# Layer-1 attention of a two-layer model: key and value loads in four buffers, token scatters behind the last product

## The chip, the cores and the metric

The kernel runs on one core of a Trainium2 chip. Such a core has five engines with queues of their own: TensorE (PE, matrix products), VectorE (DVE), ScalarE (ACT), GpSimd (POOL) and SyncE (SP, which here only issues DMAs). They meet at semaphores. The metric is the time of one execution on the device, in microseconds (us), taken as the median of a few runs.

## The reference

A batch of 16 sequences of 512 tokens with 128 features passes through two layers. Each adds an attention and a second branch to its input, both reading the layer-normed input:

```
xn = layernorm(x);  x = x + attn0(xn) + recurrent0(xn)
xn = layernorm(x);  x = x + attn1(xn) + experts1(xn)
```

The change touches attn1 and the first step of experts1. In attn1 the first axis (16) plays the sequence and the second (512) the batch; with 16 heads of 8 features:

```
q, k, v = split(xn @ in_proj.T + bias);  q = q * 8 ** -0.5
scores = q . k + q . rel_k[clip(s - t, -16, 16) + 16]
probs  = softmax(scores)
attn   = probs . v + probs . rel_v[same index]
out    = attn @ out_w.T + out_b
```

experts1 sends each of the 8192 token rows to one of 8 experts, the one with the highest router logit, and adds `down(silu(gate(x)) * up(x))` of that expert.

## The kernel before

The second layer begins with a stage that norms the input and writes q, k and v to a DRAM tensor `qkv1` and the router logits to `LOG`. Then comes the block that the change edits, from 1162.7 to about 1813 us of the span, and after it the experts' block.

The attention block works in 16 rounds (NCH = 16), one for each group of 128 batch positions and four heads. A round has four parts q = 0..3 (four query positions each), so that part k = 4n + q is the q-th of round n. The steps of a part, with their lines:

- ScalarE, `shifted_keys` (L988): seven activations add the relative-position rows to the keys `KG` and write `KP` (three buffers).
- GpSimd (L963): one product `PRD = QR * KP` over 2048 elements a partition (three buffers).
- TensorE, `scores` (L1136): sums of the products over the features, into PSUM.

Then for the whole round:

- VectorE, `maxima`: reduce (L1073), transpose (L1074), reduce (L1075), copy (L1077), transpose (L1080), which give the negated maxima `M3`.
- TensorE (L1177): adds them to the scores; ScalarE (L1009): the exponential; TensorE (L1187): its sums; VectorE: reciprocal (L1107) and normalization (L1116).

And again for each part:

- TensorE, `spread` (L1148): copies the probabilities to every feature; VectorE, `values` (L1094, seven instructions): (V + relative row) times probability, with V in `VS1`; TensorE, `sums` (L1159): sums over the keys.

The order on each engine is written out by hand and software-pipelined: in iteration n TensorE makes the denominators of round n, the scores of round n+1 and the values' sums of round n-1; VectorE does `maxima(n)`, then `values(n - 1, ..)`; ScalarE shifts keys up to part 1 of round n+2. In four of the iterations (`tail`: 5, 9, 13 and 17) TensorE also applies the output projection (L1199) and VectorE adds it to the residual (L1112).

What feeds them stands on two queues. SP loads, for each round, four pieces each of keys, queries and values; `QR`, `KG` and `VS1` have two buffers each. Its loop waits for the last product of round n (`prod_done`), loads keys and queries of round n+2, waits for the last values of round n (`pv1_done`), and loads the values of round n+2. GpSimd issues, behind the four products of each round, four of the 64 indirect DMAs (L968) that scatter the normed token rows `HX` to `sorted_x` in expert order; the first of them waits for the positions, which VectorE computes between L1033 and L1061 while round 0 runs. The block ends for all engines together, after all scatters have landed; then the experts' block loads its weights (L1259) and the sorted rows.

Of the kernel before, what the change touches and what calls it, by code (L numbers as in the profile page):

```python
# [15 lines left out]
P = 128  # L16
B = 16
S = 512
D = 128
NST = S // P  # L20
# [3 lines left out]
NG = NH // HG  # L24
# [6 lines left out]
NTILE = B * NST  # L31
# [73 lines left out]
def program(nc, a, out):  # L105
    with ExitStack() as ctx:
        def sem(name):
            return ctx.enter_context(nc.semaphore(name))
# [746 lines left out]
        def rsb(shape, dt=F32):  # L855
            rsb.n += 1
            return sb(pd, f"r{rsb.n}", shape, dt)[:]
# [15 lines left out]
        NCH = NST * NG  # L873
        NM1 = 19
        carved[0] = 0
        QR, KG, VS1 = carve([P, 2, B, P]), carve([P, 2, 4, P]), carve([P, 2, 4, P])
        KP, PRD = carve([P, 3, 4, 4, P]), carve([P, 3, 4, 4, P])
        PP, PR2 = carve([P, 2, 2, 4, P]), carve([P, 2, 4, 4, P])
        AT = rsb([P, NG, 4, P])
        sel = rsb([P, 4 * HG])  # L880
        ONEQ, DENM, ONEV, BS1 = rsb([P, 2, 2 * 4 * HG]), rsb([P, P]), rsb([P, 32]), rsb([P, 2, P])
        NAT = rsb([P, 2, P])
# [6 lines left out]
        psRank, psTot = (psPB[:, n, :].rearrange("p (j e) -> p j e", e=NE) for n in range(2))  # L889
        psTR = psO1  # L890

        qk1_in, v1_in = [sem("qk1_in0"), sem("qk1_in1")], [sem("v1_in0"), sem("v1_in1")]
        g_in, d_const, bs_ps, d_chain = sem("g_in"), sem("d_const"), sem("bs_ps"), sem("d_chain")
        kp_ready, prod_done, qk1_done, negmax_ready, sub_done, exp1_done = (sem(n) for n in (
            "kp_ready", "prod_done", "qk1_done", "negmax_ready", "sub_done", "exp1_done"))
# [13 lines left out]
        with nc.Block() as block:  # L909
            @block.sync  # L910
            def _(sp):
                def load_qk(n):
                    bq, g, s = n // NG, n % NG, n % 2
                    for c in range(4):
                        sp.dma_start(KG[32 * c:32 * c + 32, s], qkv1[1, bq, 32 * g:32 * g + 32, 4 * c:4 * c + 4, :])\
                          .then_inc(qk1_in[s], 16)
                    for c in range(4):
                        sp.dma_start(QR[32 * c:32 * c + 32, s], qkv1[0, bq, 32 * g:32 * g + 32, :, :]).then_inc(qk1_in[s], 16)

                def load_v(n):  # L920
                    bq, g, s = n // NG, n % NG, n % 2
                    for c in range(4):
                        sp.dma_start(VS1[32 * c:32 * c + 32, s], qkv1[2, bq, 32 * g:32 * g + 32, 4 * c:4 * c + 4, :])\
                          .then_inc(v1_in[s], 16)
                for c in range(4):
                    sp.dma_start(RKC[32 * c:32 * c + 32, :], a["relk"][0:32, 4 * c + 1:4 * c + 1 + NM1]).then_inc(g_in, 16)
                load_qk(0)
                sp.dma_start(iota8, a["iota8"].to_broadcast([P, NE])).then_inc(e_const, 16)
                sp.dma_start(onesm, a["ones"]).then_inc(e_const, 16)
                sp.dma_start(before, a["before"]).then_inc(e_const, 16)  # L930
                sp.dma_start(iota64, a["iota64"].to_broadcast([P, NTILE])).then_inc(e_const, 16)
                sp.dma_start(iotab, a["iotab"].to_broadcast([P, NBLK])).then_inc(e_const, 16)
                sp.dma_start(sel, a["sel"]).then_inc(g_in, 16)
                for c in range(4):
                    for h in range(HG):
                        at = 32 * c + HD * h
                        sp.dma_start(RVC[at:at + HD, :], a["relv"][4 * c + 1:4 * c + 1 + NM1, :].rearrange("m e -> e m"), allow_slow_non_contiguous=True)\
                          .then_inc(g_in, 16)
                load_qk(1)
                load_v(0)  # L940
                for t in range(4):
                    for g in range(NG):
                        sp.dma_start(WO1[32 * t:32 * t + 32, g, :], a["out_w"][32 * g:32 * g + 32, :]).then_inc(g_in, 16)
                sp.dma_start(bout_row[:, :], a["out_b"].to_broadcast([P, D])).then_inc(g_in, 16)
                load_v(1)
                for n in range(NCH):
                    if n + 2 < NCH:
                        sp.wait_ge(prod_done, 4 * n + 4)
                        load_qk(n + 2)
                        sp.wait_ge(pv1_done, 4 * n + 4)  # L950
                        load_v(n + 2)

            @block.gpsimd
            def _(pool):
                for n in range(NCH):
                    for q in range(4):
                        k = 4 * n + q
                        if q == 0:
                            pool.wait_ge(qk1_in[n % 2], 128 * (n // 2 + 1))
                        pool.wait_ge(kp_ready, k + 1)  # L960
                        if k >= 3:
                            pool.wait_ge(qk1_done, k - 2)
                        nc.gpsimd.tensor_tensor(PRD[:, k % 3], QR[:, n % 2, 4 * q:4 * q + 4].unsqueeze(2).to_broadcast([P, 4, 4, P]),  # L963
                                                KP[:, k % 3], ALU.mult).then_inc(prod_done, 1)
                    if n == 0:
                        pool.wait_ge(pos_ready, 1)
                    for j in range(4 * n, 4 * n + 4):
                        pool.indirect_dma_start(sorted_x, bass.IndirectOffsetOnAxis(pos[:, j:j + 1], 0),  # L968
                                                HX[:, j // NST, j % NST, :], None).then_inc(scattered, 16)
                pool.wait_ge(scattered, 16 * NTILE)  # L970

            @block.scalar
            def _(act):
                act.wait_ge(g_in, 16 * (4 + 1 + 16 + 16 + 1))

                def shifted_keys(n, q):
                    if n >= NCH:
                        return
                    k = 4 * n + q
                    if q == 0:  # L980
                        act.wait_ge(qk1_in[n % 2], 128 * (n // 2 + 1))
                    if k >= 3:
                        act.wait_ge(prod_done, k - 2)
                    flat_kp = KP[:, k % 3].rearrange("p t s x -> p (t s) x")
                    for m, t0, s0, w in diagonals():
                        at = 4 * t0 + s0
                        col = m - 4 * q + 15
                        ins = nc.scalar.activation(flat_kp[:, at:at + 5 * (w - 1) + 1:5, :], KG[:, n % 2, s0:s0 + w, :],  # L988
                                                   ACT.Identity, bias=RKC[:, col:col + 1])
                    ins.then_inc(kp_ready, 1)  # L990
                for q in range(4):
                    shifted_keys(0, q)
                    if q == 1:
                        act.wait_ge(bs_ps, 1)
                        nc.scalar.copy(BS1, psTR[:, 0:2, :]).then_inc(d_const, 1)
                for q in range(2):
                    shifted_keys(1, q)
                for n in range(NCH + 2):
                    shifted_keys(n + 1, 2)
                    if n >= 2:  # L1000
                        act.wait_ge(sum_done, 4 * (n - 2) + 4)
                        if (n - 2) % NG == 0 and n - 2:
                            act.wait_ge(y1_ps, (n - 2) // NG)
                        nc.scalar.copy(AT[:, (n - 2) % NG], psO1[:, :, :]).then_inc(at_done, 1)
                    if n < NCH:
                        act.wait_ge(sub_done, n + 1)
                        if n >= 2:
                            act.wait_ge(pb_done, 4 * (n - 2) + 4)
                        nc.scalar.activation(PP[:, n % 2].rearrange("p a s x -> p (a s x)"),  # L1009
                                             psS1[:, :, :].rearrange("p a x -> p (a x)"), ACT.Exp, scale=SCALE).then_inc(exp1_done, 1)  # L1010
                    shifted_keys(n + 1, 3)
                    shifted_keys(n + 2, 0)
                    shifted_keys(n + 2, 1)

            @block.vector
            def _(dve):
# [66 lines left out]
                def values(n, q):  # L1083
                    k = 4 * n + q
                    if q == 0:
                        dve.wait_ge(v1_in[n % 2], 64 * (n // 2 + 1))
                    dve.wait_ge(pb_done, k + 1)
                    if k >= 2:
                        dve.wait_ge(sum_done, k - 1)
# [1 line left out]
                    flat_p2 = PR2[:, k % 2].rearrange("p t s x -> p (t s) x")  # L1091
                    for m, t0, s0, w in diagonals():
                        at, col = 4 * t0 + s0, m - 4 * q + 15
                        ins = nc.vector.scalar_tensor_tensor(flat_p2[:, at:at + 5 * (w - 1) + 1:5, :], VS1[:, n % 2, s0:s0 + w, :],  # L1094
                                                             RVC[:, col:col + 1], flat_pb[:, at:at + 5 * (w - 1) + 1:5, :],
                                                             ALU.add, ALU.mult)
                    ins.then_inc(pv1_done, 1)
# [373 lines left out]
```

## Time and profile before

| | us |
|---|---|
| median of 3 runs (2128.0 to 2131.76) | 2131.44 |
| the profiled execution | 2132.62 |
| its span, first to last instruction | 2130.8 |
| DVE busy in the span | 1177.6 (55%) |
| PE busy in the span | 1323.5 (62%) |
| POOL busy in the span | 592.6 (28%) |
| the 64 products of GpSimd (L963) | 289.6 |
| the 64 scatters of GpSimd (L968) | 62.5 |
| the 16 first reduces (L1073) stand from | 1227.5 to 1763.1 |

The busy shares are averages over the whole program. For this change the block of the second attention matters, about 650 of the 2131 us; within it the timeline of one round, which says what each engine did and, in square brackets, how long it had been idle before and what ended that. A wait is put down to the semaphore that came last. The granted TensorE clock of the whole execution was 0.815 of full speed.

### The profile page before, as it was taken

The numbers are of one execution on the slowest core, as the hardware profiler recorded it, in microseconds if no ns is written. First come the engines' busy times: TensorE is split into PE (matmuls) and PEld (weight loads), VectorE is DVE, ScalarE is ACT, GpSimd is POOL, SyncE is SP. The second block draws the span as 40 slices with busy tenths as digits, with TensorE's granted clock in tenths as the row PEclk, the third lists the DMA queues.
The fourth block names the chain that finished last, engine by engine and source line by source line (L and its number), as shares of the span: only waits on it lengthen the run. The fifth ranks groups of instructions, "written<-read, shape, count | busy, mean of one in ns | idle before, by whom it ended". The sixth has DMA issues, their size and how long they took to land. (4 is left out here: it accounts for less than half of the span.)

```text
span 2130.8 us, 40386 instructions
## 1 busy us (share of the span) xinstructions
PE 1323.5 (62%) x14048; PEld 723.5 (34%) x14049; DVE 1177.6 (55%) x2693; ACT 813.3 (38%) x1807; POOL 592.6 (28%) x392
## 2 busy tenths in 40 slices
PE   5776747767777677777686245463646466588820
PEld 3333323333333333333353012232323134366620
DVE  4545447767777677776464466354645446244421
ACT  2333315545555455555343432424233430244410
POOL 2343310000000000000242375655647551000046
PEclk8888768888898888998887568787888778799965
DMA  5666662332223322231134302112121210311123
GB/s 180 163 171 171 173 171 52 77 91 57 57 57 78 90 56 57 56 74 44 51 108 114 70 10 70 35 53 53 54 51 44 61 36 11 111 47 44 47 60 107
DMA packets 129628, 165.82 MB, mean 78 GB/s; under 512 B 22352, under 2 KB 111312, under 8 KB 119632
## 3 DMA queue, kind: packets, MB, share of 16 engines
q1 hardware_dynamic: 124816, 150.64, 28.5%
q0 software_dynamic: 4096, 8.40, 1.3%
q10 hardware_dynamic: 576, 4.72, 0.5%
q8 instruction: 112, 1.84, 0.4%
q14 instruction: 28, 0.23, 0.0%
HBM read 86.62 MB, written 72.35 MB: 75 GB/s over the span
## 5 line engine op out<-in xcount | busy, mean ns | idle before, releaser
L657 DVE TENSOR_REDUCE NM<-psS 128x1 f32<-128x512 f32 (+3 forms) x1024 | 429.6, 472 | 187.1 <-PE psS L579 179.4
L634 ACT ACTIVATE BIG<-psST 128x512 f32<-128x512 f32 (+1 forms) x768 | 362.1, 523 | 377.7 <-PE psST L603 375.8
L963 POOL TENSOR_TENSOR BIG<-BIG 128x2048 f32<-128x2048 f32 x64 | 289.6, 4546 | 236.1 <-issue 141.5
L988 ACT ACTIVATE BIG<-BIG,r 128x128 f32<-128x128 f32 (+3 forms) x448 | 196.2, 526 | 342.7 <-DMA BIG<-qkv 300.0
L570 PE MATMUL psS<-BIG 48*128 48x512 bf16 (+3 forms) x1024 | 164.7, 334 | 211.2 <-DMA BIG<-v_stack 101.2
L552 POOL TENSOR_TENSOR BIG<-BIG 128x128 f32<-128x128 f32 x64 | 26.1, 408 | 714.4 <-DVE BIG L675 714.4
L1094 DVE SCALAR_TENSOR_TENSOR BIG<-BIG,r,psPB 128x128 f32<-128x128 f32 (+3 forms) x448 | 197.7, 513 | 42.8 <-PE psPB L1148 39.6
L614 PE MATMUL psO<-BIG 128*32 128x512 f32 (+3 forms) x2048 | 188.8, 466 | 0.0
L1187 PE MATMUL psD<-BIG,r 128*128 128x256 f32 x128 | 55.8, 612 | 184.9 <-ACT BIG L1009 184.9
L570 PEld LDWEIGHTS psS<-BIG 48*128 48x128 bf16 x1024 | 51.5, 97 | 340.6 <-DVE NM L657 202.4
L597 PE MATMUL psST<-BIG 50*128 50x512 bf16 (+3 forms) x1024 | 154.8, 323 | 15.0 <-DMA BIG<-NP 8.8
L1388 POOL DMA_INDIRECT HX<-sorted_y,pos x64 | 60.7, 949 | 297.9 <-DMA sorted_y<-BIG 278.7
L1107 DVE RECIPROCAL psD<-psD 128x256 f32<-128x256 f32 x16 | 28.3, 1766 | 199.9 <-PE psD L1187 199.9
L1360 PE MATMUL psGU<-BIG 128*128 x288 | 106.4, 493 | 23.0 <-issue 19.2
L575 PE MATMUL psS<-BIG 64*128 64x128 bf16 x1024 | 113.7, 236 | 0.0
L1298 DVE SCALAR_TENSOR_TENSOR BIG<-BIG,psGU 128x352 f32<-128x352 f32 x72 | 37.5, 521 | 134.4 <-ACT BIG L1329 134.4
L1187 PEld LDWEIGHTS psD<-BIG,r 128*128 128x128 f32 x128 | 38.1, 312 | 207.0 <-ACT BIG L1009 198.4
L603 PEld LDWEIGHTS psST<-BIG 64*128 64x128 bf16 x2048 | 97.0, 101 | 32.6 <-issue 11.9
L603 PE MATMUL psST<-BIG 64*128 64x64 bf16 x2048 | 107.5, 197 | 0.0
L1148 PE MATMUL psPB<-BIG,r 32*128 32x512 f32 x512 | 78.1, 681 | 46.6 <-DVE BIG L1094 39.1
L579 PE MATMUL psS<-BIG 64*128 64x64 bf16 x1024 | 100.1, 201 | 0.0
L403 POOL TENSOR_TENSOR OT_all<-BIG,OT_all 128x512 bf16<-128x512 f32 x32 | 42.3, 1341 | 138.9 <-ACT OT_all L329 138.9
(156 smaller groups left out, 2293.7 us busy)
## 6 DMA issues: line engine op xcount, KB each, us to landing
v_stack<-OT_all SPq DMA_DIRECT2D x16, 1024.0 KB, 4.8
BIG<-v_stack SPq DMA_DIRECT2D x16, 1024.0 KB, 13.3
BIG<-qkv SPq DMA_DIRECT2D x64, 256.0 KB, 4.7
BIG<-q_stack SPq DMA_DIRECT2D x32, 384.0 KB, 6.3
BIG<-k_stack SPq DMA_DIRECT2D x32, 384.0 KB, 10.0
qkv<-BIG SPq DMA_DIRECT2D x48, 256.0 KB, 2.4
BIG<-qkv SPq DMA_DIRECT2D x128, 64.0 KB, 2.1
q_stack<-OT_all SPq DMA_DIRECT2D x32, 192.0 KB, 2.8
```

The source lines that it names most:

```text
L570: nc.tensor.matmul(psS[:, (2 * u + ab) % 3, c0:c1], QS[r, s, 2 * g + hp, qb * P:(qb + 1) * P], KS[r, s, 2 * g + hp, 0:(qb + 1) * P], start ...
L575: nc.tensor.matmul(psS[:, (2 * u + ab) % 3, c1 - P:c1], EM[r, 0, :], EM[r, 2, :], start=False, stop=False)
L579: ins = nc.tensor.matmul(psS[:, (2 * u + ab) % 3, c1 - 64:c1], EM[r, 1, :], EM[r, 3, 64:P], start=False, stop=True)
L597: nc.tensor.matmul(psST[:, (2 * v + ab) % 3, c0:c1], KS[r, s, 2 * g + hp, kb * P:(kb + 1) * P], QS[r, s, 2 * g + hp, q0:S], start=True, st ...
L603: ins = nc.tensor.matmul(psST[:, (2 * v + ab) % 3, c0 + 64 * half:c0 + 64 * half + 64], EM[r, 2 + half, :], EM[r, 0, 0:64], start=False, s ...
L614: ins = nc.tensor.matmul(psO[GW * h:GW * (h + 1), q0:S], VG[:, s, kb, HG * g + h, :], PR[:, (v - 1 + h // 2) % PRING, h % 2, c0:c1], start ...
L634: nc.scalar.activation(PR[:, v % PRING, ab, 0:w], psST[:, (2 * v + ab) % 3, 0:w], ACT.Exp)\
L657: ins = nc.vector.tensor_reduce(NM[:, g % 2, n:n + 1], psS[:, (2 * u + ab) % 3, c0:c0 + (qb + 1) * P], AX.X, ALU.max, negate=True)
L963: nc.gpsimd.tensor_tensor(PRD[:, k % 3], QR[:, n % 2, 4 * q:4 * q + 4].unsqueeze(2).to_broadcast([P, 4, 4, P]), KP[:, k % 3], ALU.mult).th ...
L988: ins = nc.scalar.activation(flat_kp[:, at:at + 5 * (w - 1) + 1:5, :], KG[:, n % 2, s0:s0 + w, :], ACT.Identity, bias=RKC[:, col:col + 1])
L1094: ins = nc.vector.scalar_tensor_tensor(flat_p2[:, at:at + 5 * (w - 1) + 1:5, :], VS1[:, n % 2, s0:s0 + w, :], RVC[:, col:col + 1], flat_pb ...
L1360: ins = nc.tensor.matmul(psGU[:, s, c, 0:FI], XBT[:, s, :], GUWf[:, bass.ds(e * (2 * FI) + c * FI, FI)], start=True, stop=True)
```

## The change

`KG` and `VS1` get four buffers each instead of two (`VS1` moves to another part of the memory), `QR` keeps two. Keys and values of a round are loaded together by `load_kv` and share a semaphore of their buffer (`kv1_in`); queries are loaded by `load_q` (`q1_in`). At the start, keys and values of rounds 0 to 3 and queries of rounds 0 and 1 are loaded without a wait. In the loop the queries of round n+2 wait for the products of round n as before; keys and values of round n+3 wait for the values of round n-1. GpSimd's four scatters behind each round become 64 scatters behind the last product. ScalarE, VectorE and TensorE run the same instructions in the same order; only the semaphores and buffer numbers that they name differ.

```diff
-        QR, KG, VS1 = carve([P, 2, B, P]), carve([P, 2, 4, P]), carve([P, 2, 4, P])
+        QR, KG = carve([P, 2, B, P]), carve([P, 4, 4, P])
...
-        AT = rsb([P, NG, 4, P])
+        AT, VS1 = rsb([P, NG, 4, P]), rsb([P, 4, 4, P])
...
-                load_qk(1)
-                load_v(0)
+                load_kv(1)
+                load_q(1)
...
-                load_v(1)
-                for n in range(NCH):
-                    if n + 2 < NCH:
-                        sp.wait_ge(prod_done, 4 * n + 4)
-                        load_qk(n + 2)
-                        sp.wait_ge(pv1_done, 4 * n + 4)
-                        load_v(n + 2)
+                load_kv(2)
+                load_kv(3)
+                for n in range(NCH - 2):
+                    sp.wait_ge(prod_done, 4 * n + 4)
+                    load_q(n + 2)
+                    if n and n + 3 < NCH:
+                        sp.wait_ge(pv1_done, 4 * n)
+                        load_kv(n + 3)
...
-                            pool.wait_ge(qk1_in[n % 2], 128 * (n // 2 + 1))
+                            pool.wait_ge(q1_in[n % 2], 64 * (n // 2 + 1))
...
-                    if n == 0:
-                        pool.wait_ge(pos_ready, 1)
-                    for j in range(4 * n, 4 * n + 4):
-                        pool.indirect_dma_start(sorted_x, bass.IndirectOffsetOnAxis(pos[:, j:j + 1], 0),
-                                                HX[:, j // NST, j % NST, :], None).then_inc(scattered, 16)
+                pool.wait_ge(pos_ready, 1)
+                for j in range(NTILE):
+                    pool.indirect_dma_start(sorted_x, bass.IndirectOffsetOnAxis(pos[:, j:j + 1], 0),
+                                            HX[:, j // NST, j % NST, :], None).then_inc(scattered, 16)
```

GpSimd's queue from the block's start, before (L963 is the product, L968 the scatter; `[waits ..]` names semaphores):

```order
L953 UNCONDITIONAL_BRANCH [waits barrier_Pool_Activation_PE_DVE_SP_gather]
L963 TENSOR_TENSOR BIG<-BIG 128x2048 [waits kp_ready,qk1_in0]
L963 TENSOR_TENSOR BIG<-BIG 128x2048 [waits kp_ready] x2
L963 TENSOR_TENSOR BIG<-BIG 128x2048 [waits qk1_done,kp_ready]
L968 DMA sorted_x<-HX,pos 9216x128 [waits pos_ready]
L968 DMA sorted_x<-HX,pos 9216x128 x3
L963 TENSOR_TENSOR BIG<-BIG 128x2048 [waits qk1_done,kp_ready,qk1_in1]
L963 TENSOR_TENSOR BIG<-BIG 128x2048 [waits qk1_done,kp_ready] x3
```

The same queue in the changed kernel, where the product is L965 and the scatter L969, without the waits, which shortens it (L1389 are the gathers of the experts' block):

```order
L955 UNCONDITIONAL_BRANCH
L965 TENSOR_TENSOR BIG<-BIG 128x2048 x64
L969 DMA sorted_x<-HX,pos 9216x128 x64
L909 UNCONDITIONAL_BRANCH
L1381 UNCONDITIONAL_BRANCH
L1389 DMA HX<-sorted_y,pos 128x128 x64
```

Each round's products now follow the last round's directly; the wait for the positions and all 64 scatters stand behind the 64th product.

SP's queue in the loop, before, from the first load that waits (L915 keys, L918 queries, L923 values):

```order
L915 DMA BIG<-qkv 32x512 [waits prod_done]
L915 DMA BIG<-qkv 32x512 x3
L918 DMA BIG<-qkv 32x2048 x4
L923 DMA BIG<-qkv 32x512 [waits pv1_done]
L923 DMA BIG<-qkv 32x512 x3
```

And in the changed kernel (L920 keys, L923 values, L915 queries), from the last loads that wait for nothing:

```order
L920 DMA BIG<-qkv 32x512 x4
L923 DMA r<-qkv 32x512 x4
L915 DMA BIG<-qkv 32x2048 [waits prod_done]
L915 DMA BIG<-qkv 32x2048 x3
L915 DMA BIG<-qkv 32x2048 [waits prod_done]
L915 DMA BIG<-qkv 32x2048 x3
L920 DMA BIG<-qkv 32x512 [waits pv1_done]
L920 DMA BIG<-qkv 32x512 x3
L923 DMA r<-qkv 32x512 x4
```

Before, the keys of a round stood behind the wait for the values of an older one; now keys and values stand behind that wait together, for values one round older still, and the queries' loads stand between.

## Rows read from the trace of the kernel before

**Rows 1.** The page's costliest groups: the two that wait for loads.

```profile
L963 POOL TENSOR_TENSOR BIG<-BIG 128x2048 f32<-128x2048 f32 x64 | 289.6, 4546 | 236.1 <-issue 141.5
L988 ACT ACTIVATE BIG<-BIG,r 128x128 f32<-128x128 f32 (+3 forms) x448 | 196.2, 526 | 342.7 <-DMA BIG<-qkv 300.0
```

**Rows 2.** Timeline, one steady round; columns: start, duration, engine, line, tiles, count, [idle].

```profile
1433.19 1.23 DVE L1073 TENSOR_REDUCE r<-psS 128x256 f32<-128x1024 f32 x1
...
1435.57 0.29 DVE L1077 COPY r<-r 128x256 f32<-128x256 f32 x1
...
1436.86 1.82 SPq L918 DMA_DIRECT2D BIG<-qkv  x4
...
1443.88 9.12 ACT L988 ACTIVATE BIG<-BIG,r 128x128 f32<-128x128 f32 x21 [28.73 <-DMA BIG<-qkv]
1447.13 13.47 POOL L963 TENSOR_TENSOR BIG<-BIG 128x2048 f32<-128x2048 f32 x3 [10.17 <-issue]
...
1453.38 1.02 ACT L1009 ACTIVATE BIG<-psS 128x1024 f32<-128x1024 f32 x1
...
1454.45 3.52 PE L1187 MATMUL psD<-BIG,r 128*128 128x256 f32 x8 [13.94 <-ACT BIG L1009]
...
1467.55 1.22 DVE L1073 TENSOR_REDUCE r<-psS 128x256 f32<-128x1024 f32 x1
```

**Rows 3.** Timeline, round 1, which waits for no load.

```profile
1249.30 1.01 POOL L968 DMA_INDIRECT sorted_x<-HX,pos  x1 [0.17 <-issue]
...
1251.19 1.23 DVE L1073 TENSOR_REDUCE r<-psS 128x256 f32<-128x1024 f32 x1 [8.79 <-PE psS L1136]
...
1253.56 14.11 DVE L1077 COPY r<-r 128x256 f32<-128x256 f32 x1
1254.12 13.39 POOL L963 TENSOR_TENSOR BIG<-BIG 128x2048 f32<-128x2048 f32 x3
1267.70 0.45 DVE L1080 STREAM_TRANSPOSE r<-r 128x256 f32<-128x256 f32 x1
...
1268.20 3.78 PE L1177 MATMUL psS<-r,ident 128*128 128x512 f32 x4 [15.18 <-DVE r L1080]
...
1273.62 1.99 PE L1187 MATMUL psD<-BIG,r 128*128 128x256 f32 x8
...
1279.24 4.56 POOL L963 TENSOR_TENSOR BIG<-BIG 128x2048 f32<-128x2048 f32 x1 [11.73 <-PE psS L1136]
...
1285.96 1.22 DVE L1073 TENSOR_REDUCE r<-psS 128x256 f32<-128x1024 f32 x1
```

**Rows 4.** Timeline, round 0: products and router arithmetic on the vector engine.

```profile
1197.53 19.29 POOL L963 TENSOR_TENSOR BIG<-BIG 128x2048 f32<-128x2048 f32 x4 [45.52 <-ACT BIG L988]
...
1202.63 4.89 DVE L1036 TENSOR_TENSOR r<-r 128x512 f32<-128x512 f32 x1
...
1217.11 1.57 DVE L1043 TENSOR_TENSOR_SCAN r<-r 128x64 f32<-128x64 f32 x8
...
1227.52 1.20 DVE L1073 TENSOR_REDUCE r<-psS 128x256 f32<-128x1024 f32 x1
```

**Rows 5.** Timeline, the first instruction of round 5, which holds an output projection.

```profile
1391.04 1.22 DVE L1073 TENSOR_REDUCE r<-psS 128x256 f32<-128x1024 f32 x1
```

**Rows 6.** Timeline, the last round's first instruction and the next block's first load.

```profile
1763.08 1.22 DVE L1073 TENSOR_REDUCE r<-psS 128x256 f32<-128x1024 f32 x1
...
1813.21 0.35 SPq L1259 DMA_DIRECT2D BIG<-in_gate_up  x1
```

**Rows 7.** One line's instructions (L1388): the 64 gathers at the kernel's end.

```profile
L1388 POOL DMA_INDIRECT HX<-sorted_y,pos x64: 940/944/1226, 2045.0 to 2123.9; - x64
...
DMA to landing us min/median/max: 2.4/2.5/3.7
```

**Rows 8.** Windows, two stretches: length, busy PE PEld DVE ACT POOL, clock, DMA, GB/s.

```profile
1256.50:1272.50 16.00, 4.30 (x8) 1.69 (x12) 14.60 (x9) 0.48 (x1) 11.01 (x3) 0.50 0.00 0
1274.00:1286.50 12.50, 10.67 (x156) 5.44 (x158) 12.33 (x24) 2.04 (x5) 6.52 (x3) 1.00 0.02 7
```

More of the change, by code:

```diff
@@ L890, in program @@
         psTR = psO1
-        qk1_in, v1_in = [sem("qk1_in0"), sem("qk1_in1")], [sem("v1_in0"), sem("v1_in1")]
+        q1_in, kv1_in = [sem("q1_in0"), sem("q1_in1")], [sem(f"kv1_in{s}") for s in range(4)]
         g_in, d_const, bs_ps, d_chain = sem("g_in"), sem("d_const"), sem("bs_ps"), sem("d_chain")
@@ L911, in _, with load_q, load_kv @@
             def _(sp):
-                def load_qk(n):
+                def load_q(n):
                     bq, g, s = n // NG, n % NG, n % 2
                     for c in range(4):
+                        sp.dma_start(QR[32 * c:32 * c + 32, s], qkv1[0, bq, 32 * g:32 * g + 32, :, :]).then_inc(q1_in[s], 16)
+                def load_kv(n):
+                    bq, g, s = n // NG, n % NG, n % 4
+                    for c in range(4):
                         sp.dma_start(KG[32 * c:32 * c + 32, s], qkv1[1, bq, 32 * g:32 * g + 32, 4 * c:4 * c + 4, :])\
[L916 to L921, printed above, removed]
+                          .then_inc(kv1_in[s], 16)
                     for c in range(4):
                         sp.dma_start(VS1[32 * c:32 * c + 32, s], qkv1[2, bq, 32 * g:32 * g + 32, 4 * c:4 * c + 4, :])\
-                          .then_inc(v1_in[s], 16)
+                          .then_inc(kv1_in[s], 16)
                 for c in range(4):
                     sp.dma_start(RKC[32 * c:32 * c + 32, :], a["relk"][0:32, 4 * c + 1:4 * c + 1 + NM1]).then_inc(g_in, 16)
-                load_qk(0)
+                load_kv(0)
+                load_q(0)
                 sp.dma_start(iota8, a["iota8"].to_broadcast([P, NE])).then_inc(e_const, 16)
@@ L980, in shifted_keys @@
                     if q == 0:
-                        act.wait_ge(qk1_in[n % 2], 128 * (n // 2 + 1))
+                        act.wait_ge(kv1_in[n % 4], 128 * (n // 4 + 1))
                     if k >= 3:
@@ L987, in shifted_keys @@
                         col = m - 4 * q + 15
-                        ins = nc.scalar.activation(flat_kp[:, at:at + 5 * (w - 1) + 1:5, :], KG[:, n % 2, s0:s0 + w, :],
+                        ins = nc.scalar.activation(flat_kp[:, at:at + 5 * (w - 1) + 1:5, :], KG[:, n % 4, s0:s0 + w, :],
                                                    ACT.Identity, bias=RKC[:, col:col + 1])
@@ L1085, in values @@
                     if q == 0:
-                        dve.wait_ge(v1_in[n % 2], 64 * (n // 2 + 1))
+                        dve.wait_ge(kv1_in[n % 4], 128 * (n // 4 + 1))
                     dve.wait_ge(pb_done, k + 1)
@@ L1093, in values @@
                         at, col = 4 * t0 + s0, m - 4 * q + 15
[L1094 removed]
+                        ins = nc.vector.scalar_tensor_tensor(flat_p2[:, at:at + 5 * (w - 1) + 1:5, :], VS1[:, n % 4, s0:s0 + w, :],
                                                              RVC[:, col:col + 1], flat_pb[:, at:at + 5 * (w - 1) + 1:5, :],
```

## The prediction

> **What bounds the kernel now.** I read the page's costliest groups first, for who waits in the second attention and for whom; then the timeline of one of its rounds, for the order of those waits; then the one round that waited for no load; last the stage's two ends. Times below are us from the start of the span; "reduce" is the round's first DVE instruction (L1073), "copy" is L1077, "product" is L963, and rounds are numbered 0 to 15.
>
> The groups show that ScalarE's key shifts (L988) sat idle 300.0 us behind 13 waits for the q/k/v loads, and GpSimd's products another 141.5 us [rows 1]. A steady round shows where that falls: the reduce at 1433.19, the query loads issued from 1436.86, the 21 shifts at 1443.88, the exponential, which stands behind them in ScalarE's queue, at 1453.38, and TensorE's sums (L1187) at 1454.45, after 13.94 us of idle; the next reduce comes at 1467.55, so the round takes 34.36 us [rows 2]. Such rounds run from the reduce at 1285.96 to that at 1763.08: 13 rounds in 477.1 us [rows 3, 6].
>
> Round 1 waited for no load, its keys having come at the start, and yet went from 1251.19 to 1285.96: 34.8 us. There the DVE copy, 0.29 us long elsewhere [rows 2], took 14.11 us, to 1267.67, while GpSimd ran three products from 1254.12 to 1267.51 [rows 3]. This second wait is what the load wait hides today: in a steady round the copy runs at 1435.57, when GpSimd only scatters and its next products start as late as 1447.13 [rows 2].
>
> **Part one: loads ahead.** SP no longer asks for the keys behind the values of the round before. Keys and values of round n+3 follow the values of round n-1, so they are issued at about the reduce of round n+1; the key shifts that need them stand behind that round's exponential, over 14 us later. Twelve issues at 0.46 us (four took 1.81 us from 1436.86) and 7 us from the first load to the shifts [rows 2] make 12.6 us: hidden, with little to spare, and the queries have a round more. So ScalarE's 300 us of waits go. The cover is that exponential; without it about 10 us a round would come back.
>
> **Part two: no scatters between products.** GpSimd now goes from a round's fourth product straight into the next round's first three, which need only key shifts made under the old round. Late next, then, is the copy. In round 1 the fourth product ended at 1249.1 and four scatters held the next three back to 1254.12; without them these end 5 us earlier. From the end of a fourth product (1279.24 + 4.56 = 1283.80) the three take 13.4 us, to 1297.2; the reduce at 1285.96 leads to a copy request near 1288.3, in the middle of the first. If the copy gets in only when GpSimd stops, as in round 1, it ends at 1297.4, and the transposition (L1080) starts 13.6 us after the fourth product. From that transposition to the end of the next fourth product round 1 gives 1283.80 - 1267.70 = 16.1 us [rows 3]. Sum: 29.7 us a round, against 34.4.
>
> How long the copy is held is the one cost that rows bound only from far apart. The copy itself was held through three products and past every boundary between them [rows 3]. A DVE tensor_tensor (L1036) issued at 1202.63 under four products in a row took 4.89 us, one product's length, so it got in at the first boundary [rows 4]. Both ends: 0.3 us (never held) and 14.1 us. I take the copy's own row: the same instruction against the same neighbours.
>
> The Trainium skill speaks against that ("SBUF — State Buffer", "Who interferes with whom"): of VectorE's two-port operations and GpSimd, whichever issues first has the shared ports for the whole instruction, and the other waits until it is done. Read so, the copy would lose only the rest of the first product or of the second, the second rival below. L1036 agrees with the page; the copy's 14.11 us does not.
>
> **Part three: the start.** Four more loads (values of round 0) stand ahead of the last constant, which ScalarE and DVE wait for: 4 x 0.46 = 1.9 us. Round 0's four products, which ended at 1216.82, then end at 1218.7, and GpSimd starts round 1's three at once, to 1232.2, where before it waited for the positions. Under them lies the DVE's router arithmetic, with two-operand instructions from L1043 on. In L1036's manner it gets in two or three of its eight scans and stands until GpSimd stops. From L1043 at 1217.11 to the first reduce at 1227.52 are 10.4 us [rows 4], so that reduce moves to about 1242.5. The fourth product of round 1 follows 17.5 us later as before (its products are no longer late, its exponential is), at 1260; the transposition at 1273.6; the reduce of round 2, 18.3 us behind it [rows 3], at 1292.0 instead of 1285.96: 6 us lost. Bounds: 2 us (only the issues) to 9.
>
> **Part four: the end.** Three of the 13 rounds (5, 9, 13) hold the output projection; round 5 took 1433.19 - 1391.04 = 42.15 us [rows 2, 5], 7.8 more than its neighbour. I add 7 to each, since in the new round some of it lies beside the reciprocal. So the last reduce stands at 1292.0 + 13 x 29.7 + 3 x 7 = 1699.1 instead of 1763.08, 64 us earlier.
>
> Now the 64 scatters. Sixteen groups of four filled time that GpSimd would have lost waiting for loads. At the end nothing covers the whole of them. The attention's remainder from the last reduce to the next block's first load is 1813.21 - 1763.08 = 50.1 us [rows 6]; the scatters start 2.2 us before that reduce. Their pace I take from the kernel's other 64 indirect DMAs in a row: 2123.9 - 2045.0 over 63 steps is 1.252 us each, and 2.5 us until the last has landed [rows 7]. So they run from 1696.9 to 1777.0, land at 1779.5, and with 0.5 for the barrier the next block starts at 1780.0, not at 1749. GpSimd is the bound there for 31 us, half of what the rounds gain.
>
> Sum: 1780.0 - 1813.21 = -33 us. The profiled execution took 2132.62 us (span 2130.8), so 2100 us; its time stands 1.2 us above the median of the runs, 2131.44.
>
> **The rivals.** First, the forecast: copy held through three products, 2100 us. A round is uncertain by about 0.9 us (where in the round TensorE's clock rises), 12 us over 13, and the start by 4: 2086 to 2116 by itself.
>
> Second, the copy is let in at the next boundary. It is asked for 4.5 us after the fourth product, so it waits to the end of the second product, 9 us after, or with an earlier reduce to the end of the first. A round is then 21 to 25 us; with 24, and no loss at the start, the last reduce is at 1283 + 312 + 21 = 1616 and the next block at 1697: 2016 us (1975 to 2035). For it speaks L1036 [rows 4], against it the copy's own row.
>
> Third, the slower side: TensorE's clock. In round 1 it stood at 0.50, 1.2 GHz, through the wait and the start of work, and at 1.00, 2.4 GHz, from about 1274 [rows 8]; so the bias products (L1177) took 3.78 us and L1187 1.99 [rows 3], which is 3.52 in the steady round [rows 2]. TensorE will idle some 9 us in every round. If the clock does not come back before L1187, that group costs 1.6 more, and the group sums and two spreads behind it roughly double, an estimate of 2.6 more: 33.9 a round. From 32.2 a round on the scatters eat the gain; at 33.9 the time is 2155. Against it: round 1 had 15 us of idle and the clock was back in time, with the same queue of work.
>
> Fourth, the change does not remove the wait (the late loads still land behind the exponential, or another wait of the same size stands there): the rounds shorten by about 2.5, and the exposed scatters balance them: 2127 to 2138.
>
> **How the numbers follow.** Forecast 0.70, second 0.15, third 0.08, fourth 0.07. The predicted time is 2100. The range is 2005 to 2126: it holds nearly all of the forecast's own, the upper half of the second rival, and stops short of the third and fourth, leaving out 0.2. About 0.2% (4 us) is what a measurement can tell here. Faster: 0.69 + 0.15 + 0.01 = 0.85. Same: 0.05 from the fourth. Slower: 0.08 + 0.02 = 0.10.
>
> **What would show it.** In the changed profile: no DMA wait before the key shifts; the copy near 9 us in every round from 1 to 14, ending within 0.2 us of GpSimd's third product; rounds of 29.7 between reduces; 64 scatters at 1.25 us from about 1697, with the next block's first load behind the last of them and DVE done 30 us before. Short copies (5 us or less) would make the second rival right; L1187 at 3.5 us or more in most rounds, the third; ScalarE waiting for loads, the fourth. A scatter pace over 1.8 us would undo the forecast from the other end.

## The result and the profile after

The changed kernel takes 2011.74 us (median of 4 runs, 2011.01 to 2017.76) against 2131.6 us for the kernel before (4 runs, 2128.0 to 2134.32): a ratio of 0.9445, 95% interval 0.9422 to 0.9468. That is 120 us less where 31 were forecast; the forecast's 2100 us was wrong, and the second rival's 2016 us was close. The time lies inside the stated range, 2005 to 2126, but only because that range took in the upper half of the second rival; the forecast's own part of it was 2086 to 2116. The profiled execution took 2012.18 us.

Between the two profiled executions, 120.4 us apart, the difference divides like this (start of a round is its first reduce, L1073 before and L1074 after; other VectorE, TensorE and ScalarE lines have moved by one too, and the product is now L965, the scatter L969):

| | before | forecast | after |
|---|---|---|---|
| reduce of round 2 | 1285.96 | 1292.0 | 1278.96 |
| the 13 rounds up to the last reduce | 477.1 | 407.1 | 328.9 |
| last reduce to the next block's first load | 50.1 | 80.9 | 85.7 |
| the next block's first load | 1813.21 | 1780.0 | 1693.61 |

The rounds gave back 148.2 us where 70 were forecast; the start gained 7.0 where a loss of 6 was forecast (2.4 of the 7.0 are a block that began earlier in this execution: its first load was issued at 1160.36, before at 1162.73); the exposed end cost 35.6 where 31 were forecast. The rest of the span differs by under 1 us.

The page's groups that answer to [rows 1] (line, engine, operation, tiles, count | busy, mean ns | idle before and what ended it):

```profile
L965 POOL TENSOR_TENSOR BIG<-BIG 128x2048 f32<-128x2048 f32 x64 | 290.6, 4574 | 164.3 <-PE psS L1137 118.6
L989 ACT ACTIVATE BIG<-BIG,r 128x128 f32<-128x128 f32 (+3 forms) x448 | 196.0, 526 | 82.4 <-POOL BIG L965 46.8
```

ScalarE's idle time before the key shifts fell from 342.7 to 82.4 us, and its main part now ends with a product of GpSimd, not with a load of keys: part one did what it says. (The rest, 35.6 us once at the block's start, is the wait for the constants, which was there before.) A round that answers to [rows 2], from the timeline (start, duration, engine, line, tiles, count, idle before):

```profile
1297.82 18.09 POOL L965 TENSOR_TENSOR BIG<-BIG 128x2048 f32<-128x2048 f32 x4 [7.49 <-PE psS L1137]
...
1304.54 1.22 DVE L1074 TENSOR_REDUCE r<-psS 128x256 f32<-128x1024 f32 x1
...
1306.92 4.61 DVE L1078 COPY r<-r 128x256 f32<-128x256 f32 x1
...
1311.56 0.44 DVE L1081 STREAM_TRANSPOSE r<-r 128x256 f32<-128x256 f32 x1
...
1312.06 3.78 PE L1178 MATMUL psS<-r,ident 128*128 128x512 f32 x4 [5.14 <-DVE r L1081]
...
1317.14 2.00 PE L1188 MATMUL psD<-BIG,r 128*128 128x256 f32 x8
...
1329.47 1.22 DVE L1074 TENSOR_REDUCE r<-psS 128x256 f32<-128x1024 f32 x1
```

The round takes 24.93 us, not 29.7. GpSimd runs its fourth product and the next round's first three in one stretch, as foreseen. The copy's row begins where it is asked for and holds its wait: asked for at 1306.92, done at 1311.53. The second product of the new round had begun at 1306.86 (a quarter of the stretch is 4.52 us) and ended at 1311.4; the third was still to come. So the copy stands for one product and gets in at the next boundary, that is, where one product ends and the next begins. It does so in ten of the rounds 1 to 14 (4.59 to 4.62 us, each asked for 0.03 to 0.08 us after the second product began). In round 1 it took 1.08 us, and in rounds 6, 10 and 14, the ones behind an output projection, it is asked for shortly before the end of the first product, so it hardly stands:

```profile
1380.14 18.14 POOL L965 TENSOR_TENSOR BIG<-BIG 128x2048 f32<-128x2048 f32 x4 [14.84 <-PE psS L1137]
...
1386.56 1.22 DVE L1074 TENSOR_REDUCE r<-psS 128x256 f32<-128x1024 f32 x1
...
1388.94 0.43 DVE L1078 COPY r<-r 128x256 f32<-128x256 f32 x1
```

That round takes 19.72 us, 5 less than its neighbours. The stage's start and end, which answer to [rows 4] and [rows 6, 7]:

```profile
1196.46 32.68 POOL L965 TENSOR_TENSOR BIG<-BIG 128x2048 f32<-128x2048 f32 x7 [45.65 <-ACT BIG L989]
...
1216.04 14.16 DVE L1044 TENSOR_TENSOR_SCAN r<-r 128x64 f32<-128x64 f32 x8
...
1238.97 1.20 DVE L1074 TENSOR_REDUCE r<-psS 128x256 f32<-128x1024 f32 x1
...
1605.90 1.21 POOL L969 DMA_INDIRECT sorted_x<-HX,pos  x1 [0.18 <-issue]
...
1607.87 1.22 DVE L1074 TENSOR_REDUCE r<-psS 128x256 f32<-128x1024 f32 x1
...
1655.25 2.29 DVE L1113 TENSOR_TENSOR X<-psPB,X 128x2048 f32<-128x2048 f32 x1 [8.60 <-PE psPB L1200]
...
1685.68 0.95 POOL L969 DMA_INDIRECT sorted_x<-HX,pos  x1 [0.30 <-issue]
...
1693.61 0.35 SPq L1260 DMA_DIRECT2D BIG<-in_gate_up  x1
```

The 64 scatters run at (1685.68 - 1605.90) / 63 = 1.27 us each, and DVE is done at 1657.5, 36 us ahead of the next block. Behind the last scatter pass 7.0 us more, for which the instructions of line L909 have a row (count, minimum, median and maximum ns):

```profile
L909 POOLq DRAIN  x1: 5291/5291/5291, 1688.1 to 1688.1; - x1
```

GpSimd's queue drains for 5.29 us at the block's end, from 1688.1, and that too is now exposed. In the kernel before the same drain began at 1767.7, while other engines worked on until the load at 1813.21.

### The profile page after: what moved, and what is told of

The parts are those of the page before. It is cut to its first block and busy times, and to the rows that moved or that the text cites. A ratio compares the mean times of both kernels' runs of the same rounds, so it can differ in the third digit from the quotient of the medians.

```text
span 2010.4 us, 40386 instructions
## 1 busy us (share of the span) xinstructions
PE 1311.8 (65%) x14048; PEld 710.6 (35%) x14049; DVE 1220.2 (61%) x2693; ACT 815.9 (41%) x1807; POOL 591.8 (29%) x392
## 5 line engine op out<-in xcount | busy, mean ns | idle before, releaser
L965 POOL TENSOR_TENSOR BIG<-BIG 128x2048 f32<-128x2048 f32 x64 | 290.6, 4574 | 164.3 <-PE psS L1137 118.6
L989 ACT ACTIVATE BIG<-BIG,r 128x128 f32<-128x128 f32 (+3 forms) x448 | 196.0, 526 | 82.4 <-POOL BIG L965 46.8
L1095 DVE SCALAR_TENSOR_TENSOR BIG<-r,psPB 128x128 f32<-128x128 f32 (+3 forms) x448 | 197.7, 513 | 44.9 <-PE psPB L1149 41.5
L1389 POOL DMA_INDIRECT HX<-sorted_y,pos x64 | 60.5, 946 | 257.2 <-DMA sorted_y<-BIG 238.0
L1178 PE MATMUL psS<-r,ident 128*128 128x512 f32 x64 | 52.2, 963 | 81.8 <-DVE r L1081 81.8
L1330 ACT ACTIVATE BIG<-psGU 128x352 f32<-128x352 f32 x72 | 33.4, 463 | 108.1 <-PE psGU L1361 108.1
L361 DVE TENSOR_TENSOR OT_all<-psV,BIG 128x512 f32<-128x512 f32 x16 | 11.1, 691 | 108.0 <-DMA v_stack<-OT_all 108.0
```

The source lines that it names most:

```text
L1389: pool.indirect_dma_start(HX[:, b, st, :], None, sorted_y, bass.IndirectOffsetOnAxis(pos[:, j:j + 1], 0)).then_inc(gathered[b // 2], 16)
```

## The experiments

The question was why the copy stood 14.11 us in round 1 of the kernel before [rows 3] and 4.6 us or less now. Theory A: a copy asked for while GpSimd issues a scatter is kept out through all the products behind that scatter, one asked for during a product only to that product's end. Rival B: the copy always waits for the product that runs when it is asked for, and the 14.11 us have another cause, so each part of the change gains by itself. Later experiments replace A by a better rule. All kernels compute the whole reference; EARLY[n], where it is used, is the number of scatters that GpSimd issues in round n.

**Part one alone** (e1_loads_alone): the changed kernel, with four scatters behind each round's products as before.

```diff
-                pool.wait_ge(pos_ready, 1)
-                for j in range(NTILE):
+                    if n == 0:
+                        pool.wait_ge(pos_ready, 1)
+                    for j in range(4 * n, 4 * n + 4):
```

> The changed kernel with four scatters behind each round's products again, so loads ahead alone. The copy is then asked for some 4.5 us after a fourth product, under the fourth scatter, as in round 1 of the kernel before. Theory A (a request made while a scatter runs is held through the three products behind it, one made while a product runs only to that product's end): copies of about 14 us in most rounds, rounds near 34.8, time 2115 to 2135. Theory B (the copy always gets in at the next product's end, and the 14.11 us of round 1 had another cause): copies of about 5 us, rounds near 26, time 1990 to 2015.

Measured: 2088.19 us, ratio 0.9788 (0.9744 to 0.9832). A round, from the timeline:

```profile
1349.86 1.22 DVE L1075 TENSOR_REDUCE r<-psS 128x256 f32<-128x1024 f32 x1
...
1351.71 0.96 POOL L970 DMA_INDIRECT sorted_x<-HX,pos  x1 [0.30 <-issue]
...
1352.23 14.01 DVE L1079 COPY r<-r 128x256 f32<-128x256 f32 x1
...
1352.69 13.39 POOL L965 TENSOR_TENSOR BIG<-BIG 128x2048 f32<-128x2048 f32 x3
...
1366.28 0.45 DVE L1082 STREAM_TRANSPOSE r<-r 128x256 f32<-128x256 f32 x1
```

With scatters directly ahead of the three products the copy stands past two boundaries again, to their end, 14.0 to 14.1 us in eleven rounds and 13.7 in round 14, and rounds without a projection take 34.1 to 34.7 us. In rounds 6 and 10 it is asked for between the third and the fourth scatter, takes 0.29 us, and the round takes 23.8. The copies are as A has them; the time lies between the two expectations, and those two rounds, some 10 us shorter each, make most of the 27 us by which it is under A's.

**Part two alone** (e2_scatters_alone): the kernel before, loads and buffers untouched, with the 64 scatters behind the last product.

```diff
-                    if n == 0:
-                        pool.wait_ge(pos_ready, 1)
-                    for j in range(4 * n, 4 * n + 4):
+                pool.wait_ge(pos_ready, 1)
+                for j in range(NTILE):
```

> The kernel before with all 64 scatters behind the last product, its loads unchanged. Both theories: rounds stay near 34.4, since the loads set them and the products start late enough for the copy; the scatters' 81 us and about 8 us behind them (landing and the block's end on GpSimd) stand against 50 us of remaining attention, so about 37 us more, less 5 from round 1: 2155 to 2170. If the scatters had been what the rounds waited for, rounds would fall to 30 or less and the time under 2110.

Measured: 2155.62 us, 1.0114 (1.0093 to 1.0136), as expected. The page's group for the key shifts:

```profile
L987 ACT ACTIVATE BIG<-BIG,r 128x128 f32<-128x128 f32 (+3 forms) x448 | 195.8, 525 | 339.3 <-DMA BIG<-qkv 301.3
```

The load wait is the same 300 us as in [rows 1], so the rounds from 2 on don't speed up, and the end, from the last reduce to the next block's first load, grows to 86.2 us. Round 1, which waits for no load, does speed up, to 22.1 us from 34.8 [rows 3]; there the products and the copy stand so:

```profile
1244.08 18.10 POOL L963 TENSOR_TENSOR BIG<-BIG 128x2048 f32<-128x2048 f32 x4 [21.02 <-PE psS L1135]
...
1252.20 1.10 DVE L1076 COPY r<-r 128x256 f32<-128x256 f32 x1
```

This is the nearest control of all: the same round, its loads and buffers untouched, only without scatters ahead of the products, and the copy takes 1.10 us instead of 14.11. It ends 0.15 us behind the product that ran when it was asked for. One part alone gives -2.1%, the other +1.1%, both together -5.6%: earlier loads put the products under the copy, and without scatters the copy gets in between them.

**A copy that never waits** (e3_copy_as_reduce): the same values through a reduction over an axis of one element.

```diff
-chain(nc.vector.tensor_copy(BC, M2.unsqueeze(2).to_broadcast([P, 16, 4, HG])))
+chain(nc.vector.tensor_reduce(BC, M2.unsqueeze(2).unsqueeze(4).to_broadcast([P, 16, 4, HG, 1]), AX.X, ALU.max))
```

> The changed kernel with the copy written as a reduction over an axis of one element, a form of instruction that ran at its usual length beside products. Theory: the 4.6 us of the copies in ten rounds go, against 0.3 us more for the reduction in each; rounds near 20.3 (27.5 with the projection), time about 1966 (1955 to 1978). Rival: VectorE itself sets the rounds at 24 to 25 whatever the copy does, time 2005 to 2015.

Measured: 1958.71 us, 0.918 (0.9157 to 0.9203), in the expected range. From the timeline:

```profile
1379.11 18.09 POOL L965 TENSOR_TENSOR BIG<-BIG 128x2048 f32<-128x2048 f32 x4 [1.19 <-PE psS L1137]
...
1388.21 0.42 DVE L1078 TENSOR_REDUCE r<-r 128x256 f32<-128x256 f32 x1
...
1405.54 1.22 DVE L1074 TENSOR_REDUCE r<-psS 128x256 f32<-128x1024 f32 x1
```

It takes 0.42 us. It begins where a product of the stretch has just begun (the third of the four, 0.04 us earlier), the place at which the changed kernel's copy stood 4.6 us. Plain rounds fall to 19.72 us. So 5 us in each of ten rounds, 53 us in all, is what the copy's wait still costs the changed kernel.

**One scatter a round** (e4_one_scatter): does the number of scatters matter, or that there is one?

```diff
-                pool.wait_ge(pos_ready, 1)
-                for j in range(NTILE):
+                    if n == 0:
+                        pool.wait_ge(pos_ready, 1)
+                    pool.indirect_dma_start(sorted_x, ...pos[:, n:n + 1]..., HX[:, n // NST, n % NST, :], None)
+                for j in range(NCH, NTILE):
```

> The changed kernel with one scatter behind each round's fourth product and 48 behind the last. The copy is asked for 4.5 us after the fourth product, now in the middle of the next product (1.3 to 5.8 us), not under the scatter. Theory A (what counts is what GpSimd runs when the copy is asked for): held 1.3 us, rounds near 21.3, 48 scatters left at the end, time about 1951 (1940 to 1965). Rival (any scatter ahead of the products makes the copy wait for all three): copies of 9 us or more, rounds near 31, time 2060 to 2085.

Measured: 2097.11 us, 0.9835 (0.9814 to 0.9856): 12 us above the rival's range, and far from A's as it was stated.

```profile
1350.66 1.01 POOL L969 DMA_INDIRECT sorted_x<-HX,pos  x1 [0.16 <-issue]
...
1351.70 13.45 POOL L965 TENSOR_TENSOR BIG<-BIG 128x2048 f32<-128x2048 f32 x3
...
1355.04 10.27 DVE L1081 COPY r<-r 128x256 f32<-128x256 f32 x1
...
1365.34 0.45 DVE L1084 STREAM_TRANSPOSE r<-r 128x256 f32<-128x256 f32 x1
```

One scatter is enough. The copy is asked for inside the first product, 3.4 us after the scatter had left GpSimd's queue, and is still kept out past two boundaries until GpSimd stops at 1365.2. So theory A as I had put it (the copy waits behind scatters that are being issued) fell: what counts is whether a scatter stands ahead of the run of products.

**Four early** (e5_four_early): four scatters behind round 0's products, 60 at the end. Theory C: behind one scatter all later products keep the copy out past their ends. Theory D: only the products that follow a scatter without a pause do, until GpSimd next pauses.

```diff
+                    if n == 0:
+                        pool.wait_ge(pos_ready, 1)
+                        for j in range(4):
+                            pool.indirect_dma_start(sorted_x, ...pos[:, j:j + 1]..., ...)
-                for j in range(NTILE):
+                for j in range(4, NTILE):
```

> The changed kernel with four scatters behind round 0's products and 60 behind the last. Theory C (once GpSimd has issued an indirect DMA, its products no longer let the copy in at their ends, for the rest of the stage): copies of about 9 us in rounds 2 to 14, though no scatter stands near them, rounds near 29.5, time 2065 to 2090. Theory D (only products that follow a scatter without a pause of GpSimd keep the copy out): copies of 4.6 us and 0.5 us as in the changed kernel, time 2000 to 2012.

Measured: 2010.29 us, 0.9436 (0.9389 to 0.9483). D, not C:

```profile
1234.20 0.96 POOL L970 DMA_INDIRECT sorted_x<-HX,pos  x1 [0.30 <-issue]
...
1235.19 31.32 POOL L965 TENSOR_TENSOR BIG<-BIG 128x2048 f32<-128x2048 f32 x7
...
1257.55 9.12 DVE L1082 COPY r<-r 128x256 f32<-128x256 f32 x1
...
1278.21 13.56 POOL L965 TENSOR_TENSOR BIG<-BIG 128x2048 f32<-128x2048 f32 x3 [11.70 <-PE psS L1141]
...
1287.31 4.61 DVE L1082 COPY r<-r 128x256 f32<-128x256 f32 x1
```

Round 1's copy, under products that ran on from the scatters, stands to their end (1266.5), past two boundaries. GpSimd then waits, and from round 2 on every copy stands for one product at most.

**Reduction, scatters spread** (e6_reduce_spread): e3, with 36 scatters issued ahead of the fourth products, where GpSimd waits anyway.

```diff
+                EARLY = [0, 10] + [5 if n in (6, 10, 14) else 1 for n in range(2, NCH)]
...
+                        if q == 3 and EARLY[n]:
+                            if n == 1:
+                                pool.wait_ge(pos_ready, 1)
+                            for j in range(sum(EARLY[:n]), sum(EARLY[:n + 1])):
+                                pool.indirect_dma_start(...)
-                pool.wait_ge(pos_ready, 1)
-                for j in range(NTILE):
+                for j in range(sum(EARLY), NTILE):
```

> The changed kernel with the copy written as a reduction, and 36 of the 64 scatters ahead of the fourth products of rounds 1 to 15 (10, then one each, five in rounds 6, 10 and 14), where GpSimd waits 1.2 to 1.6 us a round (8 in rounds with a projection) for TensorE. Both theories, since the reduction does not ask for the port: rounds stay near 19.8; 28 scatters at the end take 35 us and 8 behind them, less than the 48.4 us of remaining attention, so the 37 us by which the scatters stuck out go: 1918 to 1932. If the scatters delay the fourth products: up to 1945.

Measured: 1925.86 us, 0.904 (0.9016 to 0.9063). Rounds still take 19.72 us, the last scatter is issued at 1590.03, and the next block's load at 1606.45 follows at once on DVE's last work:

```profile
1603.90 2.29 DVE L1119 TENSOR_TENSOR X<-psPB,X 128x2048 f32<-128x2048 f32 x1 [7.26 <-PE psPB L1206]
```

So the scatters that stuck out were worth the 33 us between e3 and e6; from the last reduce to that load the two profiles differ by 37.1 us.

**Products slightly later** (e7_later_products): if the copy of the changed kernel misses a boundary by under 0.1 us, a small delay of GpSimd should let it in. The changed kernel, with a 128x64 fill of an unused tile ahead of each round's first product.

```diff
+                            if n:
+                                nc.gpsimd.memset(DLY, 0.0)
```

> The changed kernel with a memset of 64 columns on GpSimd ahead of each round's first product, about 0.25 us. In ten rounds the copy was asked for 0.04 to 0.08 us after the second product of a run had begun. Theory (it then waits that product out; with the products 0.25 us later it is asked for ahead of the boundary): copies of 0.3 to 0.7 us in all rounds, rounds near 20, time about 1965 (1955 to 1978): a slower GpSimd makes the kernel faster. Rival (the 4.6 us are not set by the product's end): time stays within 2008 to 2016.

Measured: 1957.88 us, 0.9183 (0.9158 to 0.9209).

```profile
1293.36 0.16 POOL L963 MEMSET r<- 128x64 f32 x1
1293.47 13.69 POOL L968 TENSOR_TENSOR BIG<-BIG 128x2048 f32<-128x2048 f32 x3
...
1297.97 0.29 DVE L1081 COPY r<-r 128x256 f32<-128x256 f32 x1
...
1315.17 1.22 DVE L1077 TENSOR_REDUCE r<-psS 128x256 f32<-128x1024 f32 x1
```

Seen from the copy, the products begin some 0.08 us later than in the changed kernel. The copy now comes just ahead of the second product's start and takes 0.29 us; plain rounds take 19.6. An added instruction of 0.16 us makes the kernel 54 us faster, to within 1 us of e3, which removes the same wait by another means. Only in round 14 did the copy miss the boundary (by 0.17 us), and there it stood 4.49 us, to that product's end.

**One scatter ahead of each fourth product** (e8_scatter_ahead_of_fourth): 15 scatters in rounds 1 to 15, 49 at the end. The edit is e6's on the changed kernel, with the plain copy and

```diff
+                EARLY = [0] + [1] * (NCH - 1)
```

> The changed kernel with one scatter ahead of the fourth product of each round from 1 on and 49 at the end. The copy is asked for some 9.1 us after the fourth product began, in the second or third product behind the scatter. Theories C and D: held until GpSimd pauses after the next round's third product, copies of about 9 us, rounds near 29, time 2040 to 2075. Theory E (only the products directly behind a scatter, before the round's fourth, are affected): as the changed kernel, 1985 to 2005.

Measured: 1997.37 us, 0.9375 (0.933 to 0.942).

```profile
1311.73 1.01 POOL L967 DMA_INDIRECT sorted_x<-HX,pos  x1
...
1318.43 13.55 POOL L972 TENSOR_TENSOR BIG<-BIG 128x2048 f32<-128x2048 f32 x3 [5.69 <-PE psS L1143]
...
1327.53 4.61 DVE L1084 COPY r<-r 128x256 f32<-128x256 f32 x1
```

The time is the one E expected. But GpSimd paused for 5.69 us between scatter and products, so by D's own wording the scatter spoils nothing here; my 9 us for D overlooked the pause. The run doesn't tell D from E. Round 1 of e5 speaks against E, since the copy there stood under products behind the round's fourth; the next run tests D's pause itself.

**A pause behind the scatter** (e9_pause_after_scatter): e4, with a wait until the scatter has landed.

```diff
+                    pool.wait_ge(scattered, 16 * n + 16)
```

> The kernel with one scatter behind each round's fourth product, and now GpSimd waits there until that scatter has landed, some 2.2 us, before the next products. Theory D (products that follow a scatter without a pause keep the copy out until GpSimd stops; after a pause the copy gets in at the next product's end): the copy, asked for 4.5 us after the fourth product, falls into the product that runs from about 3.7 to 8.2 us, and is held 3 to 4 us instead of 10; rounds near 24.5, time 2000 to 2025. Rival (the scatter itself, with or without a pause, closes the port until GpSimd stops): copies of 12 us, rounds near 33, time 2120 to 2140.

Measured: 1975.07 us, 0.9273 (0.9243 to 0.9302).

```profile
1387.40 1.01 POOL L969 DMA_INDIRECT sorted_x<-HX,pos  x1 [0.16 <-issue]
...
1389.75 13.54 POOL L965 TENSOR_TENSOR BIG<-BIG 128x2048 f32<-128x2048 f32 x3 [1.35 <-DMA sorted_x<-HX,pos]
1391.77 2.65 DVE L1082 COPY r<-r 128x256 f32<-128x256 f32 x1
...
1394.45 0.45 DVE L1085 STREAM_TRANSPOSE r<-r 128x256 f32<-128x256 f32 x1
```

The same scatter, the same products, and 1.35 us of pause between them: the copy stands to the end of the running product (2.6 to 3.9 us in rounds 2 to 14), not to the end of all three. The added wait makes e4 faster by 122 us. D's rule holds. The time is 25 us under its range: plain rounds took 22 to 24 us, 23.2 in the mean, not 24.5, which makes 17 of it over 13 rounds; where the rest comes from is not shown. The pause here ends with the scatter's landing. Landing by itself doesn't let the copy in: in e4 the scatters landed 2.3 us (median) after they were issued, ahead of the second product, and the copy was kept out all the same. Whether a pause that ends before the landing would do, no run shows.

**Free start** (e10_free_start): e6, with two scatters and the wait for the positions again behind round 0's products, so that the router's arithmetic runs free.

```diff
-                EARLY = [0, 10] + [5 if n in (6, 10, 14) else 1 for n in range(2, NCH)]
+                EARLY = [2, 0] + [6 if n in (6, 10, 14) else 1 for n in range(2, NCH)]
```

> The kernel with the reduction and spread scatters, but GpSimd waits after round 0's products for the positions and issues two scatters there before it goes on, so that VectorE's router arithmetic runs without products beside it; the ten scatters ahead of round 1's fourth product go, six instead of five stand in each of rounds 6, 10 and 14, and 33 are left at the end. Theory (the router arithmetic's 12.6 us of waits at the start delay the first exponential): first reduce near 1227.5 instead of 1238.6, reduce of round 1 near 1249 instead of 1257.6, time about 1917 (1912 to 1922). Rival (round 1 is set by GpSimd's products, which then start later): 1922 to 1932.

Measured: 1912.01 us, 0.8967 (0.8942 to 0.8991), the fastest version, 5% under the changed kernel.

```profile
1216.32 1.57 DVE L1053 TENSOR_TENSOR_SCAN r<-r 128x64 f32<-128x64 f32 x8
...
1226.71 1.20 DVE L1083 TENSOR_REDUCE r<-psS 128x256 f32<-128x1024 f32 x1
```

The eight scans that took 14.16 us take 1.57, and the first reduce comes 12.3 us earlier than in the changed kernel.

## Why the prediction was wrong

**The step that failed** is the term of part two that begins "How long the copy is held": "I take the copy's own row: the same instruction against the same neighbours." The neighbours were not the same. In [rows 3] a scatter left GpSimd's queue directly ahead of the three products, and the change takes just those scatters away. With them, products without a pause behind, the copy stood 14.0 us (e1), 10.3 (e4) and 9.1 (round 1 of e5), always until GpSimd stopped; without them, or behind a pause, 0.3 to 4.6. Round 1 of e2 shows the term's own place with the scatters gone: 1.10 us. The term was 9 us from request to end; it measured 4.6 in ten rounds and 0.3 to 1.1 in the others. In the 13 rounds up to the last reduce that makes 71 of the 78 us by which they were shorter than forecast.

The rest of the round's sum was good: from the transposition to the next reduce 18.3 us were taken, and 1311.56 to 1329.47 is 17.9. With the copy's 9 us replaced by 4.6, the forecast of 29.7 a round becomes 25.3, against 24.4 to 25.6 in plain rounds. The three rounds behind a projection are 5 us shorter still.

**The second rival was right** in mechanism and time (24 us a round, 2016). Its ground was L1036 [rows 4], which got in at a boundary; the products there had no scatter ahead of them. By the rule of the Trainium skill ("SBUF — State Buffer", "Who interferes with whom") the copy waits for the one GpSimd instruction that holds the ports; the changed kernel's copies agree (4.6 us, one product's rest), and e1's 14.0 us, past two boundaries, do not. I gave it 0.15, because I weighed one row of the same instruction above one of another and didn't ask what else differed. I also placed the request "in the middle of the first" product; by the forecast's own numbers, 4.5 us behind the fourth product's end and 4.5 us for a product, it falls on a boundary, and it missed it by under 0.1 us.

**Part one, right.** No wait for keys, queries or values stands before the shifts; ScalarE's idle time fell by 260 us.

**Part three, half right.** The scans were held under the products as described (14.16 us: three of the eight stood 4.3 to 4.5 us, each to the end of a product, and the others ran when GpSimd had stopped), and the first reduce came at 1238.97 (1242.5 forecast). From there to round 2's reduce the same failed term gave 40.0 us instead of 49.5, so the start gained: round 1's copy took 1.08 us, not 9. One reading in that sum was wrong. The fourth product of round 1 "follows 17.5 us later as before", and 1260 is taken as its end; but before, from the first reduce at 1227.52, it began 17.1 us later and ended 21.6 us later, at 1249.1. In the changed kernel it ended 18.0 us after the reduce, so 17.5 came near by luck.

**Part four, right in kind.** The scatters are the bound at the end for 36 us, 31 forecast; pace 1.27 (1.252), and 7.0 us from the end of the last scatter's issue to the next block's load, where 3.0 were taken: the drain of 5.29 us, which other engines' work covered before, was missed.

**The other rivals fell.** The third: L1188 took 2.00 us in the round shown, at a granted clock of 1.00 (2.4 GHz), and 2.0 to 2.2 us in every round from 1 on, so the clock was back in time, as in [rows 3]. The fourth: the rounds shortened by far more than 2.5 us.

**Open.** Why products behind an indirect DMA keep the copy out past their boundaries, and why a pause of 1.35 us up to the landing undoes that, the runs don't show; they show only when it happens, for one form of copy and one form of product.

## What to carry to other kernels

A duration read at another place holds only if what stood ahead of it on the neighbouring engine stays as well: before taking it over, list what the change removes around it. A short VectorE copy on the critical path, beside long GpSimd operations, is worth another form (a reduction over one element) or a shift by a fraction of a microsecond. Indirect DMAs were better placed where GpSimd waits afterwards (e6, e8, e9) than straight ahead of a run of products (e1, e4). Work that filled a wait and is moved to the end costs its whole length past the others, and the queue's drain behind it.

## What the runs showed of the hardware that was not expected

- A VectorE copy of 0.29 us stood 14.0, 10.3 and 9.1 us under GpSimd products that followed an indirect DMA without a pause, and at most 4.6 us under the same products without one, or with 1.35 us of pause behind the DMA, up to its landing.
- A GpSimd fill of 0.16 us a round shortened the kernel from 2011.7 to 1957.9 us, because the copy's request had missed a product's boundary by 0.03 to 0.08 us.
- The same values through a reduction over one element took 0.42 us beside running products, and never stood.
- GpSimd's drain behind its indirect DMAs at the block's end took 5.29 us, with four of them just ahead (before) as with 64 (changed).
